# Filler matmuls, one block's normalization, a weight load and a small matmul are moved between a scan and an expert loop

## What was changed

It does seven things. The fillers become 7 (from 5) before the row weights, one after every fourth of the 16 `W_ROWS` matmuls (from one in the middle), 4 (from 3) behind them, and 3 (from 1) behind the first turn. The last of the eight blocks is normalized by ScalarE and no longer by VectorE. ScalarE makes seven copies of weight parts (from four) before it copies the last residual rows, and two (from five) behind. The load of the third pair of output weights waits only for the residual matmuls, and that of the fourth no longer for the second turned tile. The small matmul of `w_at` stands behind the first turn and before the first product; it stood behind the first two products. VectorE copies its result before it splits the second tile, no longer behind two splits of weights.

```diff
-FILL = {"placing": 10, "placed": 4, "weights": 5, "table": 1, "turned": 3, "turn": 1}
+FILL = {"placing": 10, "placed": 4, "weights": 7, "table": 1, "turned": 4, "turn": 3}
@@ sync: store_pair(b)
-                sp.wait_ge(xn_ok, min(2 * b + 2, NBLK - 1))
-                if b == B - 1:
-                    sp.wait_ge(xn_dve, 1)
+                sp.wait_ge(xn_ok, 2 * b + 2)
@@ sync, behind store_pair(3)
             sp.wait_ge(x2_ps, NQ * QB)
+            load_WO(2)
             sp.wait_ge(hc_done, NT - 1)
             sp.wait_ge(last_hc, 1)
-            sp.wait_ge(xT_ps, 2)
-            load_WO(2)
             load_WO(3)
@@ scalar
-            for i in range(EARLY + len(UPPER_AT), EARLY + 9):
+            for i in range(EARLY + len(UPPER_AT), EARLY + 12):
                 upper(i)
             x2_out(3)
-            for i in range(EARLY + 9, len(SPLITS)):
+            for i in range(EARLY + 12, len(SPLITS)):
                 upper(i)
             root(1)
-            normed(range(QBLK, NBLK - 1))
+            normed(range(QBLK, NBLK))
@@ tensor, W_ROWS
-                if j == n // 2:
+                if j and j % 4 == 0:
                     fill("table", PD[1][:, :])
@@ tensor, start of the expert loop
             x_turn(0, 0, 16)
+            pe.wait_ge(two_ok, 1)
+            pe.wait_ge(w_rows_ok, 1)
+            pe.matmul(bank[5][:, 0:COLS], w_rows[:, :], two_id[:, :], start=True, stop=True).then_inc(w_at_ps, 1)
             fill("turn", PD[1][:, :])
...
             gate(0, 0, first)
             x_turn(1, 1, 16)
             up(0, 0, first)
-            pe.wait_ge(two_ok, 1)
-            pe.wait_ge(w_rows_ok, 1)
-            pe.matmul(bank[5][:, 0:COLS], w_rows[:, :], two_id[:, :], start=True, stop=True).then_inc(w_at_ps, 1)
@@ vector, places()
                 normed(1)
-                dve.wait_ge(nmr2_ok, 1)
-                dve.tensor_scalar(xn[:, NBLK - 1, :], xs[:, NBLK - 1, :], rstd[:, 1, NBLK - 1:NBLK], nmr[:, NBLK - 1:NBLK], ALU.mult, ALU.add).then_inc(xn_dve, 1)
+                dve.wait_ge(rstd2_ok, NQ)
@@ vector, expert loop
             split_x(0, 0)
+            dve.wait_ge(w_at_ps, 1)
+            dve.tensor_copy(w_at[:, :], bank[5][:, 0:COLS]).then_inc(w_at_ok, 1)
             split_x(1, 1)
             lower(LATE[:2])
-            dve.wait_ge(w_at_ps, 1)
-            dve.tensor_copy(w_at[:, :], bank[5][:, 0:COLS]).then_inc(w_at_ok, 1)
```

More of the change, by code:

```diff
@@ L270, in build @@
         W_hi_ok, W_lo_pool, W_lo_dve, xT_split = map(sem, ("W_hi_ok", "W_lo_pool", "W_lo_dve", "xT_split"))
-        x2_dve, xn_dve, last_hc, mask_sum, count_ps = map(sem, ("x2_dve", "xn_dve", "last_hc", "mask_sum", "count_ps"))
+        x2_dve, last_hc, mask_sum, count_ps = map(sem, ("x2_dve", "last_hc", "mask_sum", "count_ps"))
         w_hi_ok, w_lo_ok = sem("w_hi_ok"), sem("w_lo_ok")
```

## What the kernel has to compute

```python
# x: (4, 256, 256), ctx: (4, 256, 128)
x = x + tanh(g_xattn) * mamba(ctx, gate=layernorm(x))      # selective scan over time, 16 states
h = layernorm(x).reshape(1024, 256)
logits = h @ gate_w                                         # 8 experts
top_logits, top_idx = top_k(logits, 2)
top_w = softmax(top_logits)
for e in range(8):
    y_e = (silu(h @ w0[e]) * (h @ w1[e])) @ wo[e]           # 256 -> 512 -> 256
    out += cw[:, e] * y_e                                   # cw: top_w at the chosen experts
x = x + tanh(g_ffn) * out
```

## Where the time went without the edit

| what | value |
|---|---|
| median of three executions | 294.13 us |
| profiled execution's own time | 294.76 us |
| span in the profile | 292.6 us |
| busy share TensorE / VectorE / ScalarE / GpSimd | 90% / 79% / 63% / 60% |
| end of the scan, start of the routing | about 148 us |
| first product of the expert loop starts | 169.61 us |
| TensorE busy, 158 to 160 us | 0.38 of 2.00 us |
| TensorE busy, 185 to 280 us | 95.00 of 95.00 us |
| granted clock of TensorE at 163 to 164, 164 to 165, 165 to 167, 167 to 168, 168 to 169 us | 1.00, 0.64, 0.50, 0.66, 1.00 |

### One profiled run, no edit

One profiled execution on the slowest core, in us unless ns is written; L12 is line 12 of the kernel. 1 busy time (PEld: TensorE's weight loads), 2 busy tenths in 40 slices (PEclk: granted clock), 3 DMA queues, 4 the chain that ended last, 5 costly groups with the idle time before them and its releaser, 6 DMA issues.

```text
span 292.6 us, 4673 instructions
## 1 busy us (share of the span) xinstructions
PE 262.8 (90%) x1178; PEld 177.3 (61%) x1179; DVE 231.3 (79%) x403; ACT 184.9 (63%) x343; POOL 175.2 (60%) x160
## 2 busy tenths in 40 slices
PE   7998697899888998888997999999999999999970
PEld 7443243344345354443475777989898989898960
DVE  2889999999999998999979759898565656565640
ACT  1895767865775657787598237575757575757530
POOL 6012368898999898989820232556564656465242
PEclk9999899999999999999999799999999999999996
DMA  7699500000000001000083245423242323343322
GB/s 237 183 383 388 204 2 0 1 0 0 0 1 2 1 0 72 0 2 1 0 288 146 92 164 196 54 56 54 54 56 54 56 54 54 54 54 54 39 25 29
DMA packets 16677, 22.73 MB, mean 78 GB/s; under 512 B 2570, under 2 KB 10290, under 8 KB 16658
## 3 DMA queue, kind: packets, MB, share of 16 engines
q1 hardware_dynamic: 11472, 16.41, 15.9%
q0 software_dynamic: 4416, 6.03, 12.9%
q10 hardware_dynamic: 770, 0.06, 0.2%
HBM read 17.38 MB, written 5.11 MB: 77 GB/s over the span
## 4 chain that ended last, share of the span: by engine, by line
PE 63%; DVE 16%; issue 9%; POOL 6%; ACT 3%; POOLq 1%; DVEq 0%; ACTq 0%
PE PD L1077 11%; PE PZ L1117 11%; PE PU L1077 10%; PE PY L873 9%; POOL hC L430 5%; DVE states L1288 4%; PE PY L1103 4%; DVE states L1294 3%; PE PZ L1068 2%; PE PU L852 2%; PE PY L868 1%; PE PU L781 1%; PE PD L818 1%; PE PZ L914 1%; PE PU L859 1%
## 5 line engine op out<-in xcount | busy, mean ns | idle before, releaser
L430 POOL TENSOR_TENSOR hC<-states,WO 128x512 f32<-128x512 f32 x63 | 79.8, 1279 | 15.9 <-PE PY L873 10.8
L1294 DVE TENSOR_TENSOR_SCAN states<-PD,states 128x512 f32<-128x512 f32 x64 | 77.5, 1212 | 1.3 <-ACT PD L638 1.1
L873 PE MATMUL PY<-hC,ident 128*128 128x512 f32 x128 | 68.1, 617 | 4.5 <-POOL hC L430 4.3
L465 POOL DMA_INDIRECT out<-lg,y_at x23 | 36.9, 1605 | 48.1 <-ACT lg L741 40.6
L638 ACT ACTIVATE PD<-WO,Aneg 128x510 f32<-128x510 f32 x64 | 43.9, 689 | 17.6 <-DVE states L1294 14.3
L451 POOL DMA_INDIRECT hC<-x_rows,x_at x23 | 27.2, 1181 | 27.9 <-DVE x_at L1497 16.8
L1288 DVE TENSOR_TENSOR states<-PU,WO 128x512 f32<-128x512 f32 x64 | 42.8, 670 | 1.3 <-POOL hC L430 1.0
L725 ACT ACTIVATE hidT_hi<-PY 128x512 fp32r<-128x512 f32 x23 | 13.8, 598 | 39.3 <-PE PY L1103 39.3
L1540 DVE TENSOR_TENSOR WO_lo<-WO,WO_hi 128x512 fp32r<-128x512 f32 x46 | 29.8, 689 | 6.2 <-issue 5.7
L873 PEld LDWEIGHTS PY<-hC,ident 128*128 128x128 f32 x128 | 22.5, 191 | 18.2 <-POOL hC L430 12.5
L1528 DVE TENSOR_TENSOR dA<-PU,dA 128x512 f32<-128x512 f32 x23 | 15.9, 691 | 21.1 <-PE PU L1077 21.1
(11 more groups left out here) (250 smaller groups left out, 505.2 us busy)
## 6 DMA issues: line engine op xcount, KB each, us to landing
W<-in_L_ffn_w SPq DMA_DIRECT2D x16, 512.0 KB, 11.0
WO<-in_L_ffn_wo SPq DMA_DIRECT2D x8, 512.0 KB, 6.0
xs<-in_x SPq DMA_DIRECT2D x2, 512.0 KB, 5.7
out<-xs SPq DMA_DIRECT2D x2, 512.0 KB, 2.8
early<-in_ctx SPq DMA_DIRECT2D x1, 512.0 KB, 4.5
x_rows<-u SPq DMA_DIRECT2D x1, 512.0 KB, 6.1
x_rows<-u SPq DMA_DIRECT2D x2, 256.0 KB, 2.1
hC<-x_rows,x_at POOLq DMA_INDIRECT x23, 3.3
```

The costliest lines, as they stand in the source:

```text
L430: pool.tensor_tensor(hC[:, n % 2, :], states[:, n % RING, :], C_rep[:, pair % C_RING, :], ALU.mult).then_inc(hc_done, 1)
L465: pool.indirect_dma_start(out=out, out_offset=bass.IndirectOffsetOnAxis(ap=y_at[:, s:s + 1], axis=0), in_=y_tile[s % 2], in_offset=None, c ...
L873: pe.matmul(PY[:, h, :], ident[:, :], hC[:, n % 2, :], start=False, stop=(m == DS - 1)).then_inc(y_done, 1)
L1294: dve.tensor_tensor_scan(states[:, n % RING, :], DEC[n % 2], states[:, n % RING, :], 0.0, ALU.mult, ALU.add).then_inc(scan_done, 1)
```

## On the chip

Run time went up by 1.1%.

| what | before | after |
|---|---|---|
| median of the executions | 294.14 us (293.31 to 294.76) | 297.28 us (297.21 to 297.42) |
| ratio to before | 1 | 1.0109, 95% interval 1.0084 to 1.0135 |
| profiled execution's own time | 294.76 us | 296.14 us |
| span in the profile | 292.6 us | 294.2 us |
| routing starts (last router matmuls) | 150.72 us | 148.81 us |

The kernel became slower by about 3.2 us (1.09% of 294.14). The two spans differ by only 1.6 us, since in the profiled execution after the change the untouched first half was 1.91 us quicker: its mean clock from 20 to 40 us was 1.00, where the trace before has 0.91. It was the quickest of the five executions after the change; the other four took 297.21 to 297.42 us, with a mean clock of 0.973 to 0.975 against its 0.989.

A forecast was written before the change was run, and what follows sets the result against it. The prediction took TensorE to bound the kernel from about 185 us on, so the end moves with when that loop is fed. Its TensorE terms, +0.8, +0.7, +0.5 and -0.7, summed to +1.3: 295.4 us, between 293.5 and 297.0.

The forecast's parts named there:

- the sum of +1.3: TensorE's routing terms: added fillers +0.8 and +0.7, work behind the first transposes +0.5, small matmul and gap gone -0.7.
- the term for the meeting of loads and gather: First transposes wait for the first gather beside 2 MB of expert weights: up to 1 us more, fillers hide the rest.
- +1.4 was forecast: On TensorE, the first transposes of x were to move from 168.56 to about 170 us.
- The row with the 5.8 us: Profile row on gathers before the change: landed in 2.8 us alone, up to 5.8 beside such a load.
- +0.8 and +0.7 ahead of the first turn: On TensorE, seven fillers end near 166.4 instead of 165.57, +0.8; two more between row matmuls and one behind, +0.7.
- +0.5 behind it: Behind the first transposes, two fillers and the moved small matmul take about 0.9, of which 0.4 was a wait anyhow.
- The way that was named to a faster kernel: Denser fillers bring the clock back two microseconds before 167; kernel ends at 292.6; faster by over 0.5% given 0.16.
- The routing chain on VectorE: Between 152 and 175 us: about level, residual copy costing about 0.45 us and the normalized block giving back 0.41.
- The wait for ScalarE's residual copy: Copy starts 1.6 us later behind seven weight copies, ends near 157.1; VectorE wants its rows at 156.64: about 0.45 us.
- The store of the last rows: Was to leave about 1 us later, eating the slack that the first gather had.
- the small matmul gave back: Later on TensorE, the small matmul and the gap before it are gone: 0.29 and 0.37, -0.7.
- The gap of 0.37 us: Gap before the small matmul at its old place on TensorE, counted as saved within the -0.7.

## Afterwards

### Why the prediction was wrong

The forecast was 295.4 us, 1.3 above before, between 293.5 and 297.0. The kernel took 297.28, about 3.2 above. It became slower, as forecast, but that was partly luck: the sum of +1.3 came mainly from the added fillers, and the larger cause was left out of it.

**Main cause.** The expert loop can't start before the first gathered tile is in SBUF and TensorE has worked off what stands ahead of its transposes. The 2 MB of output weights, loaded from 160.6 us on instead of behind the second turned tile, go out 2.5 us ahead of the first gather and make it land 6.42 us after its issue, where it lands in 3.0 us with the loads put back. The early loads alone, put into the kernel before, give 1.0110 and 1.0139 of its time: the whole loss (1.0109). Loads and fillers put back together give 1.0008.

**The step that failed** is the term for the meeting of loads and gather. The prediction said that gathers land in up to 5.8 us beside such a load, that this "could add up to 1 us more", and that the fillers hide the rest; the term was left out of its sum of +1.3. The trace has TensorE waiting 1.76 us behind its last filler, and from the last router matmuls, which open the routing (at 150.72 us before and 148.81 after), to the first turn, the transposes of the first gathered tile, it took 2.88 us more than before, where +1.4 was forecast. Even with the 5.8 us a sum would have come nearer: issued at 165.0, as before, and landed 5.8 us later, the first turn is near 171 and not near 170.

The row with the 5.8 us was also read too mildly. It is one gather, the fourth and not the third, and it was issued at 171.76 us, only 0.18 behind the first of the loads. In the change the gather comes behind all four of the transfers that make up the loads. Six profiles have the loads early (the whole change twice, the early loads alone twice, the fillers put back twice). In them the gather was issued 2.47, 3.59, 4.40, 3.29, 2.33 and 3.05 us behind the first load, and landed 6.42, 5.3, 4.59, 5.88, 6.95 and 6.02 us after that. The two add up to 8.9 to 9.3 us every time. So its landing goes by the loads: it came when they were through, whenever it was issued. That is the moment which the prediction needed.

The Trainium skill, in "DMA: Bandwidth & Descriptors", section "Queues, rings and completion order", states that each DMA engine takes turns between the queues that have work for it, packet by packet. The trace after the change shows no such turns here: from 163 to 167 us the queue of the loads moved 1389 packets and that of the gather none, though the gather had been issued at 163.06. In the kernel before, the gather issued 0.18 us behind the first load had its packets from 175 us on, in the middle of the loads, which lasted until about 180. Whether the gather's packets were not ready or were held back, no run here shows.

**Fillers.** The prediction had them cost +0.8 and +0.7 ahead of the first turn, and, with the moved small matmul, +0.5 behind it. In the trace they end 167.77 - 148.81 = 18.96 us behind the router matmuls, where TensorE reached the turn after 17.84: +1.12, so this term was a little large. With the fillers alone in the kernel before, it took 1.0035 of its time, about 1.0 us. The cost doesn't simply add to that of the loads, since it lies in the same wait: with the old fillers and the early loads the kernel still takes 1.0101 to 1.0113. The first turn starts at the later of two moments, and the change moved both by microseconds. What was missing from the prediction was the maximum of the two, in place of a sum of one of them.

With the loads alone put back the kernel takes 1.0081, more than the fillers alone explain. In that profile the clock was already at half in the matmuls of the table, which took 3.46 us against 2.42 before, and the first turn came 19.67 us behind the router matmuls, against 18.97 with the fillers alone. The kernel with the new fillers and the moved small matmul, but with ScalarE's work in the old order, takes 1.0036, so the rest points to ScalarE's part of the change.

**The clock** was read from one execution. It showed 3.4 us at half the clock in the routing, and the prediction took that for a property of the kernel. The profile of a second execution of the same changed code showed 10 us of it, and there the fillers, at 0.43 us each, and not the gather, were the last to end, half a microsecond behind it. The way that was named to a faster kernel, denser fillers that bring the clock back sooner, was not seen: the fillers alone made it slower by 0.05 to 0.66%. Where TensorE waited for the gather for 1.93 us or more behind the short fillers of before, the clock fell afterwards; in one of these profiles the first product took 2.92 us where it took 1.66 before. That the longer fillers win time beside the early loads is not shown, as the intervals of the kernels with and without them overlap.

The Trainium skill, in "TensorE: Matmul & The Clock Gate", section "Wait — 56ns, not 53.3ns?", gives 426.7 ns from start to start for matmuls of 512 columns at 1.2 GHz and 215.7 at 2.4. With the loads put back the seven fillers, nearly all at a granted clock of 0.50, took 3.00 us, 429 ns each, so the trace agrees with the first; the four at full clock took 0.97 us in the chain of waits, 242 each, a little over the second.

**What held, and one reading that did not.** The routing chain on VectorE stayed level: VectorE wrote the list of rows to gather 13.16 us behind the router matmuls after and 13.21 before. The wait for ScalarE's residual copy cost 0.28 us there (0.45 forecast), and the block that VectorE gave away 0.41. The store of the last rows went out about 0.8 us later, and became what released the first gather, at no cost: the gather was issued after 14.25 us, and 14.29 before. The two fillers and the moved small matmul took 0.45 us behind the first turn (0.5 forecast). But the small matmul gave back 0.5 us and not 0.7: the second product of the first tile began 3.23 us later than before (172.56 - 148.81 against 171.24 - 150.72), the first product of the second tile 2.73 (174.16 - 148.81 against 173.34 - 150.72). The gap of 0.37 us that was counted in was idle time of the weight load alone; TensorE was busy with matmuls until 172.88 in it.

**Left open.** In the first profile after the change another 0.8 us are lost at the very end, mostly in the last scatter's wait for the one before it. That piece is between 0.63 and 1.45 us long in the eleven profiles, 1.40 with the fillers alone and 0.79 with the loads put back, so it follows no part of the change. It is not settled how much time ScalarE's part costs beside the new fillers: the interval with it (1.0051 to 1.0111) and the one without it (1.0002 to 1.0070) overlap. But it lowers the clock: the mean granted clock was 0.973 in the 22 executions with it and late loads, and 0.978 to 0.981 in the 82 without it. TensorE is idle ahead of the table for 1.86 to 1.90 us in five of the six profiles with ScalarE's new part (0.70 in the sixth, where the matmuls in front ran at half the clock), and for 1.59 to 1.62 us in the five without it.

### What to carry to other kernels

A load moved to an earlier, free looking place is not free if the first transfer of the next stage goes out while it runs: look up what is issued in its shadow, take from the trace when the load will be through and how such a transfer landed at the same point of such a load, and carry that to its first reader. Where two things must both be done before a stage starts, forecast each moment and take the later one; undoing either of two late parts brings little back. A stage with half-clock stretches needs more than one execution to be read, since fillers cost twice as much when the clock is low.

### What the runs showed of the hardware

- The same gather of 128 rows of 1 KB landed 3.0 us after its issue on idle DMA engines, and after 6.95, 6.42, 6.02, 5.88, 5.3 and 4.59 us when 2 MB of loads had begun 2.33, 2.47, 3.05, 3.29, 3.59 and 4.40 us ahead of it: each time 8.9 to 9.3 us after the first load's issue.
- In the first profile after the change the queue of the gather moved no packet from its issue at 163.06 until 167.5 us, while that of the loads moved 1389 packets from 163 to 167.
- The time that TensorE spent at 1.2 GHz in the routing varied from execution to execution: about 3.4 us in the first profile of the changed kernel and about 10 us in the second, with the same instructions.
- The first half is the same in all kernels. In the four profiles in which the mean clock from 20 to 40 us was 1.00, the router matmuls started at 148.43 to 148.81 us; in the seven in which it was 0.83 or 0.91, at 149.63 to 151.07.
- When TensorE idled for 1.93, 2.37 and 3.20 us ahead of the first turn, the granted clock was at 0.50 in the products behind it; after 1.20 and 1.76 us of idleness it stayed at 1.00.
